# New step orders for the first feed-forward pass and the loops of an attention and FFN kernel

### What does this kernel compute?

```python
x = x + attention(x)   # 8 heads, 4 key groups, paged cache of 257 blocks of 16, window of 128, rms norm, rope, softmax
x = x + einsum('bct,bcd->bdt', x, w1[cond])             # a 32x32 matrix per sequence
x = x + einsum('bct,bcd->bdt', x, w2[subj]) + bias[subj][:, :, None]
gate = x @ Wg + (x @ Ag[subj]) @ Bg[subj]               # 256 -> 1024, rank 16
up   = x @ Wu + (x @ Au[subj]) @ Bu[subj]
h    = silu(gate) * up
x = x + h @ Wd + (h @ Ad[subj]) @ Bd[subj]              # 1024 -> 256
```

### What does the change do?

Only step lists change; every step does what it did, with one exception in form: the weights d0 and d1 have `high` and `low` as two steps in place of one `split`. In the loops `exp1` stands behind `up0` (group 0) or `up6` (group 1), `kt` and `scores` of group 1 stand one `gate` and `up` sooner, and the pieces `down_lora0`, `down_lora1`, `tail0`, `tail1`, `tail2` stand one attention stage later. In the first list `take_first`, `high` of g1 and u1, the mask, `prod` and `kt` of group 0 stand ahead of `adapt`, `scores` of group 0 stands behind `gate0`, `low` of u1 ahead of `up2`, and `den0` of group 1 ahead of `up7`. `low` of u0 moves out of the start list.

```diff
--- before.py
+++ after.py
@@ -122,11 +122,12 @@
               + ["down00", "down01", "down10", "down11", "down_lora0", "down_lora1", "tail0", "tail1", "tail2"])
 STAGES = ["kt", "scores", "top0", "top1", "exp0", "exp1", "den0", "den1", "pt0", "pt1", "pv", "wo", "mix", "xt", "xf"]
 LOOP_ORDER = (
-    [("kt", 0), "lora", "adapt", ("scores", 0), ("exp0", 0), ("exp1", 0), ("mask", 1), "gate0", ("den0", 0), ("den1", 0), "up0", "gate1", "up1", "gate2", "up2",
-     ("pt0", 0), "gate3", ("pt1", 0), "up3", ("pv", 0), "gate4", ("wo", 0), "up4", ("mix", 0), "gate5", "up5", ("kt", 1),
-     "gate6", "up6", ("scores", 1), ("exp0", 1), ("exp1", 1), ("mask", 2), "gate7", ("den0", 1), ("den1", 1), ("gather", 0), "up7", "down00", ("xt", 0), ("xf", 0),
-     "down01", ("pt0", 1), "down10", ("pt1", 1), "down11", "down_lora0", ("pv", 1), ("gather", 1),
-     "down_lora1", ("wo", 1), "tail0", ("mix", 1), "tail1", ("xt", 1), "tail2", ("xf", 1)])
+    [("kt", 0), "lora", "adapt", ("scores", 0), ("exp0", 0), ("mask", 1), "gate0", ("den0", 0), "up0", ("exp1", 0), "gate1",
+     ("den1", 0), "up1", "gate2", "up2", ("pt0", 0), "gate3", ("pt1", 0), "up3", ("pv", 0), "gate4", ("wo", 0), "up4", ("mix", 0),
+     ("kt", 1), "gate5", "up5", ("scores", 1), ("exp0", 1), "gate6", ("mask", 2), ("den0", 1), "up6", ("exp1", 1), "gate7",
+     ("den1", 1), ("gather", 0), "up7", "down00", ("xt", 0), ("xf", 0), "down01", ("pt0", 1), "down10", ("pt1", 1), "down11",
+     ("pv", 1), ("gather", 1), "down_lora0", ("wo", 1), "down_lora1", ("mix", 1), "tail0", ("xt", 1), "tail1", ("xf", 1), "tail2"])
+
 
 
 START_PE = [
@@ -138,17 +139,17 @@
 START_DVE = [
     ("kt", 0), ("qscale", 0), ("mask", 1), ("top0", 0), ("top1", 0), ("kt", 1), ("den0", 0), ("top0", 1), ("den1", 0), ("top1", 1),
     ("first", 0), ("den0", 1), ("pt0", 0), ("prod", 0), ("den1", 1), ("pt1", 0), ("low", "g0"), ("pt1", 1), ("wo", 0), ("low", "a"),
-    ("xf", 0), ("wo", 1), ("low", "b0"), ("xf", 1), ("low", "u0")]
+    ("xf", 0), ("wo", 1), ("low", "b0"), ("xf", 1)]
 START_POOL = [("den0", 0), ("den1", 0), ("den0", 1), ("den1", 1), ("gather", 0), ("gather", 1), ("load", 3)]
 FIRST_ORDER = (
-    [("use", "g0"), "lora", "adapt", ("take_first", 1), ("high", "g1"), ("high", "u1"), ("low", "b1"), "gate0", "gate1", "gate2",
-     ("kt", 0), ("prod", 1), ("mask", 0), ("use", "u0"), ("use", "b1"), "up0", ("scores", 0), ("exp0", 0), ("low", "g1"), "up1",
-     ("exp1", 0), ("den0", 0), "up2", ("low", "u1"), "gate3", ("den1", 0), "up3", ("use", "g1"), "gate4", ("use", "u1"), "up4",
-     ("pt0", 0), "gate5", ("pt1", 0), ("mask", 1), "up5", ("split", "d0"), ("pv", 0), "gate6", ("wo", 0), ("split", "d1"), "up6",
-     ("mix", 0), ("gather", 0), ("kt", 1), "gate7", ("scores", 1), ("exp0", 1), ("mask", 2), "up7", ("exp1", 1), ("den0", 1),
-     ("den1", 1), ("use", "d0"), ("use", "d1"), "down00", ("split", "ad"), ("xt", 0), ("xf", 0), "down01", ("split", "bd"),
-     ("pt0", 1), "down10", "down11", ("pt1", 1), ("use", "ad"), "down_lora0", ("pv", 1), ("gather", 1), "down_lora1", ("wo", 1),
-     "tail0", ("mix", 1), "tail1", ("xt", 1), ("use", "bd"), "tail2", ("xf", 1)])
+    [("use", "g0"), ("take_first", 1), ("low", "u0"), ("high", "g1"), ("high", "u1"), "lora", ("mask", 0), ("prod", 1), ("kt", 0),
+     "adapt", ("low", "b1"), ("use", "g0"), "gate0", ("scores", 0), ("use", "u0"), ("use", "b1"), "up0", ("exp0", 0), ("low", "g1"), ("den0", 0),
+     "gate1", "gate2", "up1", ("exp1", 0), ("low", "u1"), "up2", ("den1", 0), "gate3", "up3", ("use", "g1"), "gate4", ("pt0", 0),
+     ("use", "u1"), "up4", "gate5", ("pt1", 0), "up5", ("pv", 0), ("mask", 1), ("high", "d0"), "gate6", ("wo", 0), ("high", "d1"),
+     ("low", "d0"), "up6", ("mix", 0), ("gather", 0), ("kt", 1), "gate7", ("scores", 1), ("exp0", 1), ("mask", 2), ("den0", 1), "up7",
+     ("exp1", 1), ("low", "d1"), ("den1", 1), ("use", "d0"), "down00", ("split", "ad"), ("xt", 0), ("xf", 0), "down10",
+     ("use", "d1"), "down01", ("pt0", 1), "down11", ("pt1", 1), ("split", "bd"), ("use", "ad"), "down_lora0", ("pv", 1), ("gather", 1),
+     "down_lora1", ("wo", 1), "tail0", ("mix", 1), "tail1", ("xt", 1), ("xf", 1), ("use", "bd"), "tail2"])
 
 SPLITS = ("a", "g0", "b0", "u0", "b1", "g1", "u1", "d0", "d1", "ad", "bd")
 
```

### What does the profiler show before the change?

One profiled execution on the slowest core, in us unless ns is written; L12 is line 12 of the kernel. 1 busy time (PEld: TensorE's weight loads), 2 busy tenths in 40 slices (PEclk: granted clock), 3 DMA queues, 4 the chain that ended last, 5 costly groups with the idle time before them and its releaser, 6 DMA issues.

```text
span 238.0 us, 5141 instructions
## 1 busy us (share of the span) xinstructions
PE 210.2 (88%) x2015; PEld 191.7 (81%) x2015; DVE 144.1 (61%) x489; ACT 103.3 (43%) x288; POOL 80.3 (34%) x92
## 2 busy tenths in 40 slices
PE   7998979429759968978999999899999989899995
PEld 7886769328539968978889899797989979799994
DVE  5678979566845778984337837623774642336522
ACT  2264227576644392665136523812662381123210
POOL 3614107765877122526341300677130050000000
PEclk9999999956997999997999999999999999999999
DMA  6989959989999997980040000034100000100001
GB/s 173 291 152 152 288 170 210 229 211 291 340 195 202 170 217 77 171 155 10 25 132 6 0 3 0 3 92 141 35 1 3 3 0 3 44 0 3 0 3 44
DMA packets 57141, 25.25 MB, mean 106 GB/s; under 512 B 46493, under 2 KB 53853, under 8 KB 56541
## 3 DMA queue, kind: packets, MB, share of 16 engines
q1 hardware_dynamic: 53448, 14.07, 27.4%
q0 software_dynamic: 2944, 10.23, 16.8%
q10 hardware_dynamic: 724, 0.62, 0.8%
HBM read 17.83 MB, written 7.08 MB: 105 GB/s over the span
## 4 chain that ended last, share of the span: by engine, by line
PE 51%; DVE 18%; ACT 11%; POOL 7%; issue 6%; DMA 5%; POOLq 1%; SPq 0%
PE bank L1516 34%; ACT prob L831 8%; DVE prob L1136 3%; POOL far L699 3%; DMA table_rows<-far_probs 3%; POOL prob L712 3%; PE bank L1502 2%; PE bank L1496 2%; DMA near<-table_rows,place_i 2%; PE bank L1463 2%; PE bank L1482 2%; PE bank L1302 2%; PE bank L1290 2%; DVE gs L1175 1%; PE bank L1434 1%
## 5 line engine op out<-in xcount | busy, mean ns | idle before, releaser
L1516 PE MATMUL bank<-xf_high,gu_high 128*128 128x256 f32 x128 | 39.3, 307 | 3.8 <-DVE gu_low L1244 2.7
L699 POOL DMA_INDIRECT far<-table_rows,place_i x32 | 30.7, 961 | 28.2 <-PE bank L1489 10.6
L712 POOL TENSOR_TENSOR prob<-prob,rden 128x512 f32<-128x512 f32 x16 | 16.8, 1051 | 68.8 <-DVE rden L1148 68.6
L831 ACT ACTIVATE prob<-prob,ntop,qscale 128x160 f32<-128x160 f32 x64 | 32.5, 509 | 15.1 <-DVE ntop L1142 15.1
L1516 PE MATMUL bank<-xf_low,gu_high 128*128 128x256 f32 x128 | 36.3, 283 | 0.0
L1516 PE MATMUL bank<-xf_high,gu_low 128*128 128x256 f32 x128 | 36.2, 283 | 0.0
L1516 PEld LDWEIGHTS bank<-xf_high,gu_high 128*128 128x128 f32 x128 | 24.4, 191 | 6.0 <-DVE gu_low L1244 2.9
L868 ACT ACTIVATE th<-bank 128x256 f32<-128x256 f32 x32 | 11.9, 378 | 32.3 <-PE bank L1516 32.3
L1175 DVE SCALAR_TENSOR_TENSOR gs<-th,bank 128x256 f32<-128x256 f32 x32 | 13.4, 419 | 18.8 <-ACT th L868 18.3
L1516 PEld LDWEIGHTS bank<-xf_low,gu_high 128*128 128x128 f32 x128 | 24.5, 191 | 0.1
L1516 PEld LDWEIGHTS bank<-xf_high,gu_low 128*128 128x128 f32 x128 | 24.4, 191 | 0.0
(11 more groups left out here) (227 smaller groups left out, 533.7 us busy)
## 6 DMA issues: line engine op xcount, KB each, us to landing
table_rows<-early SPq DMA_DIRECT2D x24, 144.0 KB
table_rows<-v_laid SPq DMA_DIRECT2D x2, 576.0 KB
table_rows<-far_probs SPq DMA_DIRECT2D x2, 512.0 KB, 6.8
gu_raw<-in_Wg SPq DMA_DIRECT2D x2, 512.0 KB, 8.6
gu_raw<-in_Wu SPq DMA_DIRECT2D x2, 512.0 KB, 10.4
d_raw<-in_Wd SPq DMA_DIRECT2D x2, 512.0 KB, 9.8
out<-xs SPq DMA_DIRECT2D x8, 128.0 KB, 1.9
xs<-in_x ACTq DMA_DIRECT2D x1, 512.0 KB, 4.4
```

Source lines behind the costliest of these rows:

```text
L699: pool.indirect_dma_start(far[r][:, s, :], None, seen, bass.IndirectOffsetOnAxis(ap=far_i[:, GB * n + s:GB * n + s + 1], axis=0)).then_inc ...
L712: pool.tensor_tensor(v, v, over(scale, 2, P), ALU.mult).then_inc(prob_ready, 1)
L831: last = act.activation(v, v, ACT.Exp, bias=ntop[r][:, j:j + 1], scale=qscale[:, n, j:j + 1], accum_out=den[r][:, j:j + 1])
L1516: last = pe.matmul(dst, w[a], x[b], start=start and n == 0, stop=stop and n == 2)
```

### What were the times without the change?

| | |
|---|---|
| time, median of 3 runs | 241.55 us (239.25 to 241.72) |
| the profiled execution | 239.96 us, span 238.0 us |
| PE busy | 210.2 us (88%) |
| DVE busy | 144.1 us (61%) |
| ACT busy | 103.3 us (43%) |
| POOL busy | 80.3 us (34%) |
| chain that ended last, by engine | PE 51%, DVE 18%, ACT 11%, POOL 7%, issue 6%, DMA 5% |
| mean granted TensorE clock | 0.964 |

### What was predicted before the run?

The prediction took TensorE to set the time, so only its waits could be won back: 2.2 + 1.4 + 0.6 + 1.8 = 6.0 us, against 1.0 us lost at the opening. From 241.55 us that gave 236.5 us, range 232.5 to 241 us.

### Did it help?

The edit saved 4.1% of the run time.

| | before | after |
|---|---|---|
| median of the runs | 241.63 us (4 runs, 239.25 to 242.75) | 234.24 us (4 runs, 230.32 to 236.37) |
| profiled execution, span | 239.96 us, 238.0 us | 235.42 us, 233.4 us |
| ratio after to before | | 0.959 (95% interval 0.951 to 0.968) |

The kernel is faster by 4.1% (3.2 to 4.9%), which is 9.9 us of 241.6. So the lists are compared by stages, from one pair's first adapter matmul to the next pair's, read from TensorE's timeline. The ratio compares the faster executions of the two kernels (for the changed one 230.32 and 233.06 us), so it is not the quotient of the medians, and the profiled one of the changed kernel is not among them.

What follows compares the result with a forecast made beforehand.

Steps and rivals of the forecast that it cites:

- the mechanism that the prediction named: First list: low part of u1 comes late because VectorE waits for a tanh behind four exponentials of 2.03 us.
- the term for the loops: Loops: the other probability waits, 1.7 us, and some waits for the product of an eighth go, about 1.8 us together.
- The low part of u1: First list: placed ahead of the step it held up, most of TensorE's 2.7 us wait goes, about 2.2 us.
- The probabilities in the first list and the clock: First list: normalisation starts about 1.4 us sooner, cutting a 2.2 us wait; faster clock on 18 matmuls behind saves 0.6 us.
- The opening of the first list: First list's start: key transposes and copies ahead of the adapter's product, ScalarE taking g1 and u1 first, cost 1 us.
- The strongest way to the other side: Opening: u1 or gathered keys land several microseconds late, 8 us lost, 243.5 us; chance of over 1% slower 0.12.

### Why was the prediction right in its direction and too small in its size?

The forecast was 236.5 us from 241.55, 2.1% faster, with 232.5 to 241 us as range. Measured were 4.1% (3.2 to 4.9%) by the ratio, which puts the changed kernel at 231.8 us (0.959 of 241.63), just below the range; the median of its four runs, 234.24 us, lies inside it, so the size of the miss is less sure than that the change helps.

**The main cause.** The change adds and removes no work; it wins back time in which TensorE stood still. Half of the gain lies in the two loops: each fell from 42.3 to 39.9 us, and with the new loop list alone they fell as far, 4.9 us together. The other half lies in the first list, 50.7 to 46.4 us, and there one step carries most: with the low part of the weight u1 moved ahead of the tanh-bound step `up2`, and nothing else in that list, it fell from 51.1 to 47.6 us. This was the mechanism that the prediction named. The first list's gain depends on the clock at its opening: 4.7 us between executions at full clock, 2.7 us between those at a low one.

**The step that failed: the term for the loops.** The prediction gave the loops 1.8 us for both; they gave 4.9 us. It took that term from the view of TensorE's waits, which shows 3.9 us in both loops, and of these it counted only the waits for probabilities (1.5 us there, and it said 1.7) and some of the 0.9 us for an eighth's product. It left out 1.1 us for the low part of the next pair's input and 0.4 us ahead of `mix`. Both the count and the measure were too small. The view measures from the modelled end of a matmul's record (0.28 us long) and not from where the next could have started (0.12 us behind it), so it shows 0.55 us where 0.70 us was lost; read start to start the loops lost 2.6 and 3.0 us, and after the change 0.35 and 0.8 us. And the adapter and last pieces of the down product (the tails) standing one attention stage later, to which the sum gave nothing, were worth 0.7 us per loop: with them alone a loop took 41.6 us.

**What the parts do.** The prediction let the waits for probabilities go without asking what the sooner scores put ahead of a tanh. Group 1's keys and scores one `gate` and `up` sooner, alone, made a loop slower, 42.9 us: eight exponentials (4.15 us) then stand ahead of a tanh, and TensorE waits 1.7 us for the product behind it. The exponentials in halves round a tanh, alone and with group 1's second half behind `up7`, gave nothing, 42.4 us. Together, without the tails, they gave 40.55 us, 1.8 us per loop. So the halves are what lets the sooner scores pay.

**The low part of u1.** Predicted 2.2 us off a wait of 2.7 us, measured 3.5 us with no other step of the first list moved. The term left out the clock. In three of the four profiles with the old place of this step the clock fell to 0.63 over the 4.6 us behind the wait; with the wait gone it stayed at 1.00. That is worth 1.6 us, as the way from the end of the wait to group 1's scores took 12.3 us with the low clock and 10.7 us with the full one. Wait and clock together would be 4.4 us (2.8 and 1.6), an estimate; 0.6 us came back in two short waits start to start, and the rest was not traced. In the fourth, that of the kernel before, it stayed at 1.00 too.

**The probabilities in the first list and the clock.** Predicted 1.4 us off a wait of 2.2 us and 0.6 us of clock. The wait did go, but a wait of 2.5 us for the low part of the weight d1 took its place. The change had moved this step behind `exp1` in the list, where on VectorE maxima, masks and products are ahead of it. The chain of waits of the changed kernel shows them (start us, us, what):

```profile
104.41 1.19 DVE mask L1045 x4
...
106.54 0.55 DVE h_low L1169
107.08 1.35 DVE d_low L1245
...
108.48 1.94 PE bank L1517 x9
```

The clock fell behind it as before (0.63 for 4.6 us). The stretch from group 1's scores to the last tail went from 19.3 to 19.7 us: this term came out at -0.4 us and not +2.0. With the low part of d1 moved ahead of the keys of group 1 it fell to 17.4 us, but 1.1 us of that came back as a wait ahead of group 1's scores, so about 1.2 us was left lying.

**The opening of the first list.** Predicted: 1 us lost, since DMA was 0.99 busy and ScalarE must take g1 and u1 first. Neither weight nor key was late: from the first adapter matmul on TensorE waited there only 0.3 us, for the adapter's own low part, and never for a DMA. From the kernel with u1 alone moved to the changed one, both at full clock, the way to group 1's scores fell from 26.5 to 25.1 us, so the other moves ahead of that point gave 1.4 us together. They were not run one by one, so which gave it is open. At a low clock 1.6 us is lost again, more than these moves gave, which was seen with the new first list alone (26.7 us).

The strongest way to the other side, late loads, did not come.

### What carries over to other kernels?

Price a wait of a pipelined engine from start to start against its usual step, not from the idle time between records, and add up all of them in the stage: many of 0.2 to 0.9 us made half of this gain. When a step moves sooner in a list that all engines walk in order, ask what it puts behind itself on the slower engines; the sooner scores paid only after the exponentials were split round the tanh. A step moved out of the way (here the low part of d1) has its own deadline, and if it misses it the old wait comes back under a new name. Count with a stand of TensorE the slow matmuls behind it: here 1.6 us for a stand of 2.2 to 2.7 us.

### What did the hardware show that was not expected?

- Seven of the eight profiles have a stand of TensorE of 2.2 to 2.5 us in the first list ahead of the last pieces. In six of them the granted clock fell behind it (0.63 over 4.6 us in the changed kernel), and in one, with the same wait, it stayed at 1.00; the difference was 1.6 us.
- Where TensorE had stood 2.7 us for u1 in the first list (four profiles), the clock fell behind it in three, to 0.63 over 4.6 us. In the fourth, that of the kernel before, it stayed at 1.00, and there it had been 0.54 at the opening.
- At the opening of the first list the clock was between 0.50 and 0.58 in three profiles and 1.00 in five, for old and new lists alike. The old list reached group 1's scores after 29.6 us at the low clock and 30.0 us at full clock. This does not mean that the low clock was free: it cost 1.2 us up to the end of the wait for u1 (18.9 against 17.7 us), and the 1.6 us came back behind that wait, where this profile alone had the full clock. The new list, without that wait, was later by 1.6 us (26.7 against 25.1 us).
- The start section, with hardly a difference in its code, ended between 71.3 and 78.1 us in the eight profiles. This is more than any part of the change is worth, and only stages told the parts apart.
